# Attention scores from two float32r parts on two 64-row tiles, in place of three bf16 parts

**Trace summary.** The page is one execution under the profiler, slowest core; times in us unless marked ns, Lnnn a source line. Parts: engine busy times, 40 slices in busy tenths (PEclk is TensorE's granted clock), DMA queues, the critical chain, the costliest instruction groups (busy, mean ns, idle before and its releaser), DMA issues. The chain is left out here.

```text
span 2472.5 us, 40562 instructions
## 1 busy us (share of the span) xinstructions
PE 2171.1 (88%) x12485; PEld 1305.8 (53%) x12485; DVE 1450.7 (59%) x3137; ACT 981.4 (40%) x1437; POOL 631.5 (26%) x943
## 2 busy tenths in 40 slices
PE   5699999999999999999999999769968999999890
PEld 4334453453453453443444443448757777777770
DVE  3577869768768768768768775272212323333454
ACT  1216636636636636536636546421112222222110
POOL 2103223123113113213212211126660000000676
PEclk9769999999999999999999999879989999999995
DMA  3614414514514514514514522146663333232776
GB/s 105 134 36 106 109 60 106 126 61 88 143 57 93 143 54 95 133 53 106 132 55 100 126 55 75 62 133 213 202 200 115 122 112 115 97 107 85 228 246 198
DMA packets 185406, 283.39 MB, mean 115 GB/s; under 512 B 22940, under 2 KB 152604, under 8 KB 178972
## 3 DMA queue, kind: packets, MB, share of 16 engines
q1 hardware_dynamic: 170876, 245.30, 35.8%
q0 software_dynamic: 14336, 35.67, 4.7%
HBM read 145.79 MB, written 135.00 MB: 114 GB/s over the span
## 5 line engine op out<-in xcount | busy, mean ns | idle before, releaser
L1007 DVE TENSOR_REDUCE mx<-sm 128x1 f32<-128x512 f32 (+3 forms) x1536 | 764.1, 549 | 134.5 <-PE sm L600 126.0
L817 ACT ACTIVATE prob<-st 128x1024 f32<-128x1024 f32 (+3 forms) x768 | 582.3, 811 | 368.6 <-PE st L645 368.0
L597 PE MATMUL sm<-ka,qa 96*128 96x512 bf16 (+3 forms) x1536 | 488.8, 347 | 44.5 <-DVE mx L1007 20.3
L894 POOL TENSOR_SCALAR_AFFINE_SELECT prob<-prob 128x256 f32<-128x256 f32 x512 | 207.7, 412 | 812.2 <-ACT prob L817 807.9
L645 PE MATMUL st<-qa,ka 99*128 99x512 bf16 (+3 forms) x1536 | 377.2, 334 | 30.8 <-ACT prob L817 12.5
L597 PEld LDWEIGHTS sm<-ka,qa 96*128 96x128 bf16 x1536 | 147.1, 99 | 420.9 <-DVE mx L1007 304.4
L660 PE MATMUL pv<-prob,v 128*32 128x512 f32 (+3 forms) x3072 | 332.3, 505 | 1.4 <-POOL prob L894 1.0
L600 PE MATMUL sm<-maskb,identb 128*128 128x128 bf16 x1024 | 235.3, 231 | 0.0
L645 PEld LDWEIGHTS st<-qa,ka 99*128 99x128 bf16 x1536 | 129.4, 100 | 138.0 <-ACT prob L817 37.8
L570 PE MATMUL st<-big,w_qk 128*128 128x512 f32 x384 | 168.1, 595 | 7.3 <-DVE big L974 6.5
L1545 PE MATMUL dn<-wed,e_in 128*128 128x256 f32 x640 | 148.7, 385 | 24.6 <-DVE e_in L1658 23.2
(11 more groups left out here) (190 smaller groups left out, 2772.5 us busy)
## 6 DMA issues: line engine op xcount, KB each, us to landing
qk_parts<-parts SPq DMA_DIRECT2D x64, 384.0 KB, 3.3
ka<-qk_parts SPq DMA_DIRECT2D x192, 128.0 KB, 7.4
queues<-zero SPq DMA_DIRECT2D x32, 640.0 KB, 3.7
xg<-queues SPq DMA_DIRECT2D x40, 512.0 KB, 4.0
expert_out<-eo SPq DMA_DIRECT2D x40, 512.0 KB, 2.9
qa<-qk_parts SPq DMA_DIRECT2D x32, 384.0 KB, 4.8
h_rows<-hx SPq DMA_DIRECT2D x8, 1024.0 KB, 4.4
qa<-qk_parts SPq DMA_DIRECT2D x32, 256.0 KB, 5.5
```

The costliest lines, as they stand in the source:

```text
L597: ins = pe.matmul(sm[:, max_bank(k), 0:w], qa[0:AUG, slot, hh, P * i:P * (i + 1)], ka[0:AUG, slot, hh, k0:k0 + w], start=True, stop=not diag)
L817: a(prob[:, n % 4, :, off:BANK], st[:, 2 * p:2 * p + 2, off:BANK], ACT.Exp).then_inc(a_exp.sem, 1)
L894: nc.gpsimd.affine_select(out=at, in_=at, compare_op=ALU.is_ge, fill=0.0, base=0, pattern=[[0, 2], [1, P]], channel_multiplier=-1).then_in ...
L1007: nc.vector.tensor_reduce(mx[:, hh, kk:kk + 1], sm[:, max_bank(k), 0:w], AX.X, ALU.max, negate=True).then_inc(m_dve.sem, 1)
```

**Old kernel.**

| what | value |
|---|---|
| time, median of 3 runs | 2470.67 us (2468.52 to 2475.48) |
| span of the profiled execution | 2472.5 us |
| TensorE busy | 2171.1 us (88%) |
| VectorE busy | 1450.7 us (59%) |
| ScalarE busy | 981.4 us (40%) |
| GpSimd busy | 631.5 us (26%) |
| mean granted TensorE clock | 0.940 |
| maxima's score blocks on TensorE, with the masks | 488.8 and 235.3 us |
| transposed scores on TensorE | 377.2 us |
| product with v on TensorE | 332.3 us |
| reductions for the maxima on VectorE | 764.1 us |

**Reference program.**

```python
h = embed[hashed_ids] @ proj_w.T * scale
x = layernorm(h)
q_lat, k_lat, v_lat = (x @ Wq_down, x @ Wk_down, x @ Wv_down)   # 16 heads of 64 each
q = concat(q_lat @ Wq_up_c, rope(q_lat @ Wq_up_e))              # 8 + 8 features
k = concat(k_lat @ Wk_up_c, rope(k_lat @ Wk_up_e))
v = v_lat @ Wv_up
scores = q @ k.T / sqrt(16)                                     # causal
y = softmax(where(causal, scores, -inf)) @ v
h = h + y @ Wc
h = h + mixture_of_experts(layernorm(h))   # 8 experts, top 2, capacity, and a shared one
```

**Change tried.** q and k are split into two float32r parts, and three products of parts are kept: 48 rows per head, and 2 rows for the maximum. Heads are stored in pairs, one on partitions 0 to 63 and one on 64 to 127, so the products of a pair address two 64-row tiles of the array. The blocks for the maxima are reordered so that the two heads of a pair follow each other, and the mask is added by two bf16 matmuls on the 64 rows of the same tile, of 128 and 64 columns. The middle part and its operations go: one subtraction fewer on VectorE, two copies fewer on ScalarE and one subtraction fewer on GpSimd in each of the four steps of a batch's front, and two operations fewer where the maxima are split. The parts in DRAM are 4 bytes wide in place of 2.

```diff
 UNITS = B * UB
-PARTS = 3
-AUG = 6 * DH
+PARTS = 2
+AUG = 3 * DH
+ROWS = AUG + PARTS
 VW = DH + 1
 E, EI, TOPK = 8, 256, 2
...
 ENDS = [range(0, 4), range(8, 12)]
-MAX_ORDER = [(hh, k) for hh in (0, 1) for part in ENDS for k in part] \
-    + [(hh, k) for hh in range(UH) for k in range(4, 8)] \
-    + [(hh, k) for hh in (2, 3) for part in ENDS for k in part]
+MAX_ORDER = [(hh, k) for part in ENDS for k in part for hh in (0, 1)] \
+    + [(hh, k) for p in (0, 2) for k in range(4, 8) for hh in (p, p + 1)] \
+    + [(hh, k) for part in ENDS for k in part for hh in (2, 3)]
...
-        parts = sb("parts", [P, 2, 2, PARTS, BANK], BF16)
-        res = sb("res", [P, 2, 2, BANK])
-        rot, rot_b = sb("rot", [P, BANK]), sb("rot_b", [P, BANK])
+        parts = sb("parts", [P, 2, 2, PARTS, BANK], F32R)
+        rot, rot_b = sb("rot", [P, 2, BANK]), sb("rot_b", [P, BANK])
         v_next = sb("v_next", [P, TILES, H, DH])
         v = sb("v", [P, TILES, H * VW + DH])
-        qa, ka = sb("qa", [P, UB, UH, T], BF16), sb("ka", [P, UB, UH, T], BF16)
+        qa, ka = sb("qa", [P, UB, UH // 2, T], F32R), sb("ka", [P, UB, UH // 2, T], F32R)
+        qa_raw, ka_raw = qa[:].bitcast(F32), ka[:].bitcast(F32)
         prob = sb("prob", [P, 4, 2, BANK])
         mx = sb("mx", [P, UH, len(MAX_BLOCKS)])
         nmax = sb("nmax", [P, UH, TILES])
-        m_parts, m_res = sb("m_parts", [UH * TILES, PARTS, P], BF16), sb("m_res", [UH * TILES, P])
+        m_parts = sb("m_parts", [UH * TILES, PARTS, P], F32R)
...
                     c, side = divmod(s, 2)
-                    alone(sp, f_pool.sem, f_pool.by(f"le{s}", b), waited_sp)
-                    alone(sp, f_act.sem, f_act.by(f"me{s}", b), waited_sp)
                     for y_ in range(2):
+                        if y_:
+                            alone(sp, f_pool.sem, f_pool.by(f"le{s}", b), waited_sp)
+                        else:
+                            alone(sp, f_dve.sem, f_dve.by(f"lc{s}", b), waited_sp)
                         sp.dma_start(
                             keep["parts"][b, side, :, y_, :, BANK * c:BANK * (c + 1)].rearrange("p r t -> r p t"),
-                            parts[:, side, y_]).then_inc(parts_stored[side].sem, 16)
+                            parts[:, side, y_].bitcast(F32)).then_inc(parts_stored[side].sem, 16)
...
-                heads = slice(UH * q, UH * (q + 1))
                 features = [keep["parts"][b, side].rearrange("part y (d h) t -> (part y d) h t", h=H) for side in range(2)]
 
-                for r0, n in ((0, 3), (3, 2), (5, 1)):
-                    sp.dma_start(qa[DH * r0:DH * (r0 + n), q], features[0][0:DH * n, heads]).then_inc(aug_loaded[q].sem, 16)
-                for r0, part in enumerate((0, 0, 0, 1, 1, 2)):
-                    sp.dma_start(ka[DH * r0:DH * (r0 + 1), q], features[1][DH * part:DH * (part + 1), heads]
-                                 ).then_inc(aug_loaded[q].sem, 16)
+                for x in range(2):
+                    heads = slice(UH * q + x, UH * (q + 1), 2)
+                    for r0, r1, p0 in ((0, DH, 0), (DH, AUG, 0)):
+                        sp.dma_start(qa_raw[64 * x + r0:64 * x + r1, q], features[0][p0:p0 + r1 - r0, heads]
+                                     ).then_inc(aug_loaded[q].sem, 16)
+                    for r0, r1, p0 in ((0, 2 * DH, 0), (2 * DH, AUG, 0)):
+                        sp.dma_start(ka_raw[64 * x + r0:64 * x + r1, q], features[1][p0:p0 + r1 - r0, heads]
+                                     ).then_inc(aug_loaded[q].sem, 16)
...
                 alone(sp, t_dve.sem, t_dve.by("lo", u), waited_sp)
-                sp.dma_start(keep["max"][u].rearrange("p r q -> r p q"), m_parts[:]).then_inc(m_stored.sem, 16)
+                sp.dma_start(keep["max"][u].rearrange("p r q -> r p q"), m_parts[:].bitcast(F32)).then_inc(m_stored.sem, 16)
                 alone(sp, m_stored.sem, m_stored.by(u), waited_sp)
-                sp.dma_start(qa[AUG:AUG + PARTS, q].rearrange("p h t -> p (h t)"),
-                             keep["max"][u].rearrange("p r q -> p (r q)")).then_inc(m_loaded.sem, 16)
+                for x in range(2):
+                    sp.dma_start(qa_raw[64 * x + AUG:64 * x + ROWS, q],
+                                 keep["max"][u].rearrange("r (p x n) t -> r x p (n t)", x=2, n=TILES)[:, x]
+                                 ).then_inc(m_loaded.sem, 16)
...
-                ins = pe.matmul(sm[:, max_bank(k), 0:w], qa[0:AUG, slot, hh, P * i:P * (i + 1)], ka[0:AUG, slot, hh, k0:k0 + w],
+                p, x = divmod(hh, 2)
+                rows = slice(64 * x, 64 * x + AUG)
+                ins = pe.matmul(sm[:, max_bank(k), 0:w], qa[rows, slot, p, P * i:P * (i + 1)], ka[rows, slot, p, k0:k0 + w],
                                 start=True, stop=not diag)
                 if diag:
-                    ins = pe.matmul(sm[:, max_bank(k), w - P:w], identb[:], maskb[:], start=False, stop=True)
+                    rows = slice(64 * x, 64 * (x + 1))
+                    for g in range(2):
+                        ins = pe.matmul(sm[:, max_bank(k), w - P + 64 * g:w], identb[rows, g], maskb[rows, g, 64 * g:],
+                                        start=False, stop=(g == 1))
                 ins.then_inc(m_pe.sem, 1)
...
                     for x in range(2):
-                        hh = 2 * p + x
-                        ins = pe.matmul(st[:, hh, off:BANK], ka[0:AUG + PARTS, q, hh, P * j:P * (j + 1)],
-                                        qa[0:AUG + PARTS, q, hh, BANK * c + off:BANK * (c + 1)], start=True, stop=True)
+                        rows = slice(64 * x, 64 * x + ROWS)
+                        ins = pe.matmul(st[:, 2 * p + x, off:BANK], ka[rows, q, p, P * j:P * (j + 1)],
+                                        qa[rows, q, p, BANK * c + off:BANK * (c + 1)], start=True, stop=True)
                     ins.then_inc(a_st.sem, 1)
...
-                        for k in blocks[p:p + 1]:
-                            max_block(u + 2, (q + 2) % UB, k)
+                        if p == 0:
+                            for k in blocks[:2]:
+                                max_block(u + 2, (q + 2) % UB, k)
...
-                    act.wait_ge(f_dve.sem, f_dve.by(f"rc{s}", b))
-                    a(parts[:, side, 0, 1, :], res[:, s % 2, 0, :], ACT.Copy).then_inc(f_act.sem, 1)
                     act.wait_ge(f_dve.sem, f_dve.by(f"qe{s}", b))
-                    a(parts[:, side, 1, 0, :], rot[:], ACT.Copy).then_inc(f_act.sem, 1)
-                    act.wait_ge(f_dve.sem, f_dve.by(f"re{s}", b))
-                    a(parts[:, side, 1, 1, :], res[:, s % 2, 1, :], ACT.Copy).then_inc(f_act.sem, 1)
+                    a(parts[:, side, 1, 0, :], rot[:, s % 2], ACT.Copy).then_inc(f_act.sem, 1)
...
                     c, side = divmod(s, 2)
                     stored = parts_stored[side]
                     alone(pool, stored.sem, stored.by(b, 2 * (s // 2)), waited_pool)
-                    for y_, (r, m_) in enumerate((("rc", "mc"), ("re", "me"))):
-                        alone(pool, f_dve.sem, f_dve.by(f"{r}{s}", b), waited_pool)
-                        alone(pool, f_act.sem, f_act.by(f"{m_}{s}", b), waited_pool)
-                        nc.gpsimd.tensor_tensor(parts[:, side, y_, 2, :], res[:, s % 2, y_, :], parts[:, side, y_, 1, :],
-                                                ALU.subtract).then_inc(f_pool.sem, 1)
+                    alone(pool, f_act.sem, f_act.by(f"he{s}", b), waited_pool)
+                    nc.gpsimd.tensor_tensor(parts[:, side, 1, 1, :], rot[:, s % 2], parts[:, side, 1, 0, :],
+                                            ALU.subtract).then_inc(f_pool.sem, 1)
...
+                    dve.wait_ge(parts_stored[side].sem, parts_stored[side].by(b, 2 * (s // 2)))
+                    dve.wait_ge(f_act.sem, f_act.by(f"hc{s}", b))
+                    tt(parts[:, side, 0, 1, :], st[:, bank[0], :], parts[:, side, 0, 0, :], ALU.subtract).then_inc(f_dve.sem, 1)
                     dve.wait_ge(f_pool.sem, f_pool.by(f"le{s - 2}", b) if s >= 2 else f_pool.before(b))
-                    dve.wait_ge(f_act.sem, f_act.by(f"hc{s}", b))
-                    tt(res[:, s % 2, 0, :], st[:, bank[0], :], parts[:, side, 0, 0, :], ALU.subtract).then_inc(f_dve.sem, 1)
                     dve.wait_ge(f_pe.sem, f_pe.by(f"e{s}", b))
-                    tt(rot[:], st[:, bank[1], :], cos[:, cols], ALU.mult).then_inc(f_dve.sem, 1)
+                    tt(rot[:, s % 2], st[:, bank[1], :], cos[:, cols], ALU.mult).then_inc(f_dve.sem, 1)
                     dve.wait_ge(f_pe.sem, f_pe.by(f"r{s}", b))
                     tt(rot_b[:], st[:, bank[2], :], sin[:, cols], ALU.mult).then_inc(f_dve.sem, 1)
                     dve.wait_ge(f_dve.sem, f_dve.by(f"t2{s}", b))
-                    tt(rot[:], rot[:], rot_b[:], ALU.add).then_inc(f_dve.sem, 1)
+                    tt(rot[:, s % 2], rot[:, s % 2], rot_b[:], ALU.add).then_inc(f_dve.sem, 1)
```

(59 more changed lines are left out.)

**Outcome.** Run time went up by 14.6%.

| what | before | after |
|---|---|---|
| time, median | 2469.6 us (2467.55 to 2475.48) | 2868.66 us (2832.26 to 2913.81) |
| span of the profiled execution | 2472.5 us | 2830.5 us |
| mean granted TensorE clock | 0.940 | 0.789 |
| TensorE busy | 2171.1 us (88%) | 2537.9 us (90%) |
| VectorE busy | 1450.7 us (59%) | 1415.7 us (50%) |

The ratio of after to before is 1.146, 95% interval 1.143 to 1.149; it compares the two shorter executions of after (both 2832 us, clock 0.789), the other two took 2905 and 2914 us at a clock of 0.757 and 0.755. The whole difference lies in attention: from the first score product to the last product with v the kernel before takes 1461 us (110.37 to 1571.64 us of the span) at a mean clock of 0.96, the kernel after 1820 us (110.16 to 1930.30 us) at 0.72.

What follows compares the result with a forecast made beforehand. Attention units were taken as bounded by VectorE's unchanged work, with TensorE also near its limit. Gains of 36 us in units and 16 us in fronts gave 2471 - 36 - 16 = about 2419 us, range 2375 to 2475 us.

Steps and rivals of the forecast that it cites:

- However short TensorE's part becomes, a unit can give back only VectorE's idle time.: Attention units: VectorE's reductions for the maxima stay, so gain is limited to its idle 2.2 to 2.8 us per unit.
- TensorE ends at about the same length at worst and some 6 us shorter: Attention unit: 48 pairs take 11 to 13 us, where 96 bf16 matmuls took about 15 us; masks add about 2 us.
- 1.2 us of gain: Attention: gain counted in each of 30 units, 36 us in all, less than VectorE's full idle time.
- The price of a load, 0.14 us: Score products: f32 weight load with its start, read from eight transposes in 1.09 us; two loads at most 0.27 us.
- A pair really runs on both tiles.: Score products: a pair of heads overlapping on two tiles takes about 0.23 us in place of two matmuls.
- The masks grow by 32 matmuls, about 2 us.: Attention unit: 32 more mask matmuls add about 2 us to TensorE's work.
- The shorter front gives about 2 us per batch.: Fronts of the eight batches: the shorter chain of splitting gives about 2 us each, 16 us in all.
- The strongest way to the other side: Attention: no tile overlap, every f32 load shows, 22 us against 15 us per unit, about 2600 us; slower had chance 0.17.

**Why the prediction was wrong.**

The prediction was 2419 us, faster, with a range to 2475 us; measured were 2832 to 2914 us against 2470.

**The main cause: the changed score products, float32r on two 64-row tiles, let TensorE's granted clock fall to 1.2 GHz for over half of attention.** The mean clock of the launch went from 0.940 to 0.789, that of attention from 0.96 to 0.72, and attention took 1820 us in place of 1461, which is the loss but for 3 us. In a unit with the clock at 0.59 the changed kernel needs 50.59 us for what took 34.46 us; TensorE is busy 48.80 us of that. That it is the clock was shown by adding work: with 768 useless full-height matmuls the changed kernel took 2687 us (2660 to 2723 us, clock 0.942 to 0.912), 145 us less than without them, while the same added work made the bf16 version 44 us slower.

The reading that fits all runs is that the clock falls when too little of the array's height is at work. With only the rows of the bf16 score products cut to 64, in the kernel before and with nothing else changed, the clock was 0.690 and the time 3349 us. With both heads of a pair on one 64-row tile (the second computed from the first one's factors) the changed kernel took 3468 us at 0.679. With its parts in bf16, on the same rows and two tiles, it took 2497 us at 0.901, so 64-row tiles by themselves do not take the clock away as long as two of them run together. The Trainium skill ("TensorE: Matmul & The Clock Gate", section "What's actually happening") ties the gate to how busy TensorE has been; the busy time of these traces is not that measure, since 58.15 busy us of 58.21 went with a clock of 0.52.

**The second cause: float32r as a type.** With the same added matmuls and the clock at 0.942 in both, float32r parts took 2660 us and bf16 parts 2542 us: 118 us. At full clock a pair of 512 columns on two tiles takes 0.34 us in float32r and 0.22 us in bf16. The trace shows weight loads of 0.18 to 0.19 us in place of 0.09 us. The Trainium skill's same page, section "Weight-path perf modes — Fast Weight Load (FWL) and DoubleRow", lets its fast weight load act only for types that are not FP32, and the measured loads agree. That the loads alone, and not another property of the type, make the 118 us was not isolated.

**The two are not independent.** With bf16 parts and no added work the changed kernel is 335 us faster than with float32r. Some 118 us of these are the price at full clock; the other 217 us or so, a difference of runs, go with the clock. Why the clock falls so much further in float32r was not shown. That the same rows are at work over 0.34 us in place of 0.22 us, and so less of the array on average, fits, but no run separates it from the type itself.

Point by point:

- *"However short TensorE's part becomes, a unit can give back only VectorE's idle time."* It held no bound of the loss: I took the clock of the kernel before, 1.00 in both stretches that I read, as a given of the kernel and not as something that its 96 rows earn. This is the step that failed: the clock stood in the rows, and no term of the sum had it, while it went from 0.96 to 0.72 in attention. The 2.2 to 2.8 us that I put for the idle time were also read from pieces of units; in whole units, of 32 to 42 us, VectorE is idle for 4 to 12 us.
- *"TensorE ends at about the same length at worst and some 6 us shorter"*, since a pair takes about 0.23 us and two f32 loads at most 0.27 us. At full clock this term was mis-sized, not upside down: a pair of 512 columns takes 0.34 us, and in the one unit with a clock of 1.00 in both kernels TensorE is about 0.9 us busier and the unit about 2.6 us longer, front work aside, in place of 1.2 us of gain. The price of a load, 0.14 us, was read from transposes that follow each other; the loads of the score products take 0.18 to 0.19 us.
- *A pair really runs on both tiles.* Right where the two blocks follow each other: at a clock of 0.50 a masked pair needs 0.80 us, and 1.57 us when both heads are put on one tile. The Trainium skill's section "Measured speedup vs the span model" on the same page has such packing overlap, and this run agrees in direction.
- *The masks grow by 32 matmuls, about 2 us.* Not the cost. With the mask back as one full-height matmul per block, 1024 fewer in all, the kernel took 3314 us: each then stands between the two heads of a pair, and a masked pair needs 1.88 us in place of 0.80 at the same clock.
- *The shorter front gives about 2 us per batch.* Not shown. The stretch with the front went from 80.32 to 77.11 us with the clock at 1.00 in both, but 2.4 of these 3.2 us are products for v that moved into the next stretch, and the stretch also holds a whole unit of attention.
- *The strongest way to the other side*, no overlap and every load visible, 2600 us: the side was right, the mechanism half. The tiles overlap; the type does cost time (118 us at equal clock, with the loads as its likely reason); and the larger share, the clock, was missing.

**What to carry to other kernels.**

Fewer contraction rows are not free work saved: a matmul of 512 columns streams as long with 64 rows as with 99, and if half-filled matmuls dominate a stage, the chip may run the whole stage, untouched products included, at half the clock. Before packing small matmuls on row tiles, keep the pairs adjacent, with nothing full-height between them, prefer bf16 parts where their precision is enough, and look at the granted clock of the stage first. If a change leaves the busy share at 90% and everything gets slower alike, look at the clock row before the instruction rows; one useless full-height matmul per pair of blocks, added as a test, told here that it was the clock.

**What the runs showed of the hardware that was not expected.**

- Rows alone move the clock: 96 and 99 rows ran the units of attention at 0.90 to 1.00, 64 rows of the same bf16 matmuls at 0.50 to 0.56 in most units, with TensorE busy 58.15 of 58.21 us in one of them.
- Added work can shorten a kernel: 768 matmuls of 128 rows and 512 columns took the time from 2832 to 2687 us.
- A full-height matmul between two 64-row tiles is expensive beyond its own length: 1024 mask matmuls of 128 rows in place of 2048 of 64 rows took the kernel from 2832 us to 3314 us, the clock from 0.789 to 0.695. A masked pair of 512 columns went from 0.44 to 1.18 us at full clock and from 0.80 to 1.88 us at half, more than the 1.57 us of both heads on one tile at half clock.
- Two 512-column float32r matmuls on two tiles take 0.34 us at full clock, two in bf16 0.22 us.
- float32r weights of 128 columns load in 0.18 to 0.19 us on a half-height tile as on the full one, bf16 in 0.09 us; in the expert stage, where float32r products of 512 columns on 128 rows follow each other every 0.23 us, that difference was hidden, with the pairs on two tiles it was not.
